# The seam between attention and feed-forward rebuilt: x side on pairs of tiles, other PSUM banks, another order of the gate/up products

## What was changed

Slots 12 to 15 still lay the x side over the attention, but now of two tiles at a time (pair 0 there, pair 1 from slot 14 to 17, pairs 2 and 3 from slot 17 to 21): each instruction of the x side covers 512 columns instead of 256, by tables that say in which slot each step of a pair stands. The tensor `xc` is gone, the shift works in place. PSUM banks: gate/up of even tiles stays in banks 0 to 2, that of odd tiles goes from 3 to 5 to 5 to 7; the transposes of h have banks 3 and the upper half of 4, y the lower half of 4, and for the last three tiles the second part of the transposes has a bank of gate/up. The first part of the transposes of h has four chunks of 128 instead of three. Gate/up is computed in the order 0, 1, 2 of its banks, and Silu waits for the gate's banks alone. Gate/up 0 and 1 stand around the last numerators of the attention in slot 16. The transposes of h of T come after gate/up T+2 instead of T+1, the down product of T in step T+3 instead of T+2, so there is one step more in all (T from 0 to 10, and the x side of pair 0 outside it). On VectorE slots 16 and 17 have a list of their own, `seam`.

```diff
 LAST_SLOT = FFN_SLOT + OWN + 3
+X_NORM_IN = {12: 0, 14: 1, 17: 2, 18: 3}
+X_SHIFT_IN = {12: 0, 15: 1, 17: 2, 19: 3}
+X_SCALE_IN = {13: 0, 16: 1, 18: 2, 20: 3}
+X_ABS_IN = {14: 0, 16: 1, 18: 2, 20: 3}
+X_ROUND_IN = {14: 0, 17: 1, 19: 2, 21: 3}
...
         NX, NH = D // BLK, FF // BLK
-        FA = FC // 2
+        FA = 4
         ha, h, hv = sb("f_ha", [P, 2, FC * P]), sb("f_h", [P, 2, FF]), sb("f_hv", [P, 2, FF])
         hs = sb("f_hs", [P, FF])
-        f_xn, xc, h2 = sb("f_xn", [P, 2, D]), sb("f_xc", [P, 2, D]), sb("f_h2", [P, 4, D])
-        xv, xa, xs, xq = sb("f_xv", [P, 2, D]), sb("f_xa", [P, 2, D]), sb("f_xs", [P, D]), sb("f_xq", [P, 2, D])
-        xqTH, xqTL = (sb(n, [P, 2, DC, P], F32R) for n in ("f_xqTH", "f_xqTL"))
-        xmax, xsc, xnsc, xr = (sb(n, [P, 4, NX]) for n in ("f_xmax", "f_xsc", "f_xnsc", "f_xr"))
+        f_xn, h2 = sb("f_xn", [P, 2 * D]), sb("f_h2", [P, 2, 2 * D])
+        xv, xa, xs, xq = (sb(n, [P, 2 * D]) for n in ("f_xv", "f_xa", "f_xs", "f_xq"))
+        xqTH, xqTL = (sb(n, [P, 2, DC, 2, P], F32R) for n in ("f_xqTH", "f_xqTL"))
+        xmax, xsc, xnsc, xr = (sb(n, [P, 2, 2 * NX]) for n in ("f_xmax", "f_xsc", "f_xnsc", "f_xr"))
         hmax, hsc, hnsc, hr = (sb(n, [P, 4, NH]) for n in ("f_hmax", "f_hsc", "f_hnsc", "f_hr"))
 
 
@@ -226,12 +237,13 @@
         numT = banks[:, 4, :].rearrange("p (j n) -> p j n", j=SETS)
         numer = banks[:, 4, :].rearrange("p (h e) -> p h e", e=RW)
         state_sum = banks[:, 5, 0:HEADS * VE].rearrange("p (c h e) -> p c h e", c=DC, e=VE)
-        gu_ps = [banks[:, 3 * p:3 * p + 3].rearrange("p b n -> p (b n)") for p in range(2)]
-        xT_ps = [banks[:, 3 * p, 0:D].rearrange("p (c n) -> p c n", c=DC) for p in range(2)]
-        hTb_ps = [banks[:, 3 * p + 1, 0:(FC - FA) * P] for p in range(2)]
-        hTa_ps, y_ps = banks[:, 6, 0:FA * P], banks[:, 7, 0:D]
+        GU_BANK = (0, 5)
+        gu_ps = [banks[:, b:b + 3].rearrange("p b n -> p (b n)") for b in GU_BANK]
+        hTa_ps, y_ps = banks[:, 3, 0:FA * P], banks[:, 4, 0:D]
+        HTB_AT = {T: (4, D) for T in range(OWN - 3)} | {OWN - 3: (0, 0), OWN - 2: (5, 0), OWN - 1: (0, 0)}
+        hTb_ps = [banks[:, b, lo:lo + (FC - FA) * P] for b, lo in (HTB_AT[T] for T in range(OWN))]
         qa_ps = banks[:, 4, :]
-        ha_ps = [gu_ps[p][:, 1024 - FA * P:1024 - FA * P + FF] for p in range(2)]
+        ha_ps = [gu_ps[p][:, 512:512 + FF] for p in range(2)]
 
...
+            def x_shift(k):
+                pool.wait_ge(F["xn"], 2 * k + 2)
+                after(pool, F["xv"], k - 1)
+                two = h2[:, k % 2, :].rearrange("p (t d) -> p t d", t=2)
+                nc.gpsimd.tensor_tensor(two, f_xn[:].rearrange("p (t d) -> p t d", t=2),
+                                        cb_row[:].unsqueeze(1).broadcast_to([P, 2, D]), ALU.mult).then_inc(F["xc"], 1)
+                pool.wait_ge(F["xc"], k + 1)
+                nc.gpsimd.tensor_tensor(two, two, sb_row[:].unsqueeze(1).broadcast_to([P, 2, D]), ALU.add).then_inc(F["h2"], 1)
+
+            def x_divide(k):
+                pool.wait_ge(F["xr"], k + 1)
+                after(pool, F["xs"], k)
+                nc.gpsimd.tensor_tensor(blocks(xv[:]), blocks(h2[:, k % 2, :]), per_block(xr[:, k % 2, :], 2 * NX),
+                                        ALU.mult).then_inc(F["xv"], 1)
+                nc.gpsimd.tensor_scalar(xnsc[:, k % 2, :], xmax[:, k % 2, :], -SIX, -TINY, ALU.mult, ALU.min).then_inc(F["xnsc"], 1)
+
+            def x_scale(k):
+                pool.wait_ge(F["xqn"], k + 1)
+                after(pool, F["xT"], k)
+                pool.wait_ge(F["xnsc"], k + 1)
+                nc.gpsimd.tensor_tensor(blocks(xq[:]), blocks(xa[:]), per_block(xnsc[:, k % 2, :], 2 * NX),
+                                        ALU.mult).then_inc(F["xq"], 1)
+
+            def h_scale(T):
+                p, t = T % 2, T % 4
...
+                pool.wait_ge(F["hnsc"], T + 1)
+                for n, (lo, hi) in enumerate(pieces(T)):
+                    pool.wait_ge(F["hqn"], made(T, n))
+                    nc.gpsimd.tensor_tensor(blocks(ha[:, p, lo:hi]), blocks(ha[:, p, lo:hi]),
+                                            per_block(hnsc[:, t, lo // BLK:hi // BLK], (hi - lo) // BLK),
+                                            ALU.mult).then_inc(F["hq"], 1)
+
+            def h_divide(T):
+                for n, (lo, hi) in enumerate(pieces(T)):
+                    pool.wait_ge(F["hr"], made(T, n))
+                    after(pool, F["hs"], made(T - 2))
+                    nc.gpsimd.tensor_tensor(blocks(hv[:, T % 2, lo:hi]), blocks(h[:, T % 2, lo:hi]),
+                                            per_block(hr[:, T % 4, lo // BLK:hi // BLK], (hi - lo) // BLK),
+                                            ALU.mult).then_inc(F["hv"], 1)
+
+            def feed_forward(s):
+                T = s - FFN_SLOT
+                early = s < TILES
+                if s in X_SCALE_IN:
+                    x_divide(X_SCALE_IN[s])
+                if s in X_ROUND_IN and not early:
+                    x_scale(X_ROUND_IN[s])
+                if 0 <= T - 1 < OWN:
+                    h_scale(T - 1)
+                if s in X_SHIFT_IN:
+                    x_shift(X_SHIFT_IN[s])
+                if s in X_ROUND_IN and early:
+                    x_scale(X_ROUND_IN[s])
+                if 0 <= T < OWN:
+                    h_divide(T)
 
             constants()
...
+            def feed_forward(s):
+                T = s - FFN_SLOT
+                if T == 0:
+                    gate_activated(0)
+                    merged_transposed(s - 2)
+                if s in X_ABS_IN and s <= FFN_SLOT:
+                    x_abs(X_ABS_IN[s])
+                if T == 0:
+                    numerators_copied(s - 1)
+                if 0 <= T - 3 < OWN:
+                    h_high(T - 3)
+                if 0 <= T - 1 < OWN:
+                    h_abs(T - 1)
+                if s in X_ABS_IN and s > FFN_SLOT:
+                    x_abs(X_ABS_IN[s])
+                if T == 1:
+                    x_norm(X_NORM_IN[s])
+                if 0 < T < OWN:
+                    gate_activated(T)
+                if s in X_TRANSPOSE_IN and T > 0:
+                    x_high(X_TRANSPOSE_IN[s])
+                if T == 1:
+                    merged_transposed(s - 2)
+                if s in X_NORM_IN and T != 1:
+                    x_norm(X_NORM_IN[s])
 
             loads()
             condition()
...
+            def x_transposes(k):
+                if k == 0:
+                    b = take(BANK[("xT",)], (F["xTL"], 1))
+                else:
+                    b = xT_of(k)
+                    pe.wait_ge(F["h"], made(2 * k - 2))
+                pe.wait_ge(F["xq"], k + 1)
+                for ch in range(DC):
+                    for j in range(2):
+                        last = nc.tensor.transpose(b[:, (2 * ch + j) * P:(2 * ch + j + 1) * P],
+                                                   xq[:, j * D + ch * P:j * D + (ch + 1) * P], ident[:])
+                last.then_inc(F["xT"], 1)
+
             def attention(s):
                 g, jobs = front_jobs(s)
                 own = is_own(s)
...
-            def feed_forward(T):
-                def there(ahead):
-                    return 0 <= T + ahead < OWN
-                if there(0):
-                    p = T % 2
+            def gate_up(T, parts):
+                p = T % 2
+                base = GU_BANK[p]
+                if 0 in parts:
                     if T < 2:
-                        for bank in range(3 * p, 3 * p + 3):
+                        for bank in range(base, base + 3):
                             take(bank, None)
                     if T == 0:
                         pe.wait_ge(W["guL_ready"], GU_JOBS)
-                        pe.wait_ge(W["wdL_ready"], WD_JOBS)
-                    pe.wait_ge(F["xTL"], T + 1)
-                    for piece in (0, 2, 1):
...
+            def hidden_transposes(T):
+                p = T % 2
+                if T == 0:
+                    pe.wait_ge(F["pad"], 1)
+                    for bank in (3, 4):
+                        take(bank, None)
+                pe.wait_ge(F["hq"], made(T, 0))
+                after(pe, F["hqTLa"], T)
+                for f in range(FA):
+                    last = nc.tensor.transpose(hTa_ps[:, f * P:(f + 1) * P], ha[:, p, f * P:(f + 1) * P], ident[:])
+                last.then_inc(F["hTa"], 1)
+                pe.wait_ge(F["hq"], made(T))
+                after(pe, F["hqTLb"], T)
+                if HTB_AT[T][0] == 4:
+                    after(pe, F["out"], T)
+                else:
+                    pe.wait_ge(F["sg"], min(T + 2, OWN))
+                for f in range(FA, FC):
+                    last = nc.tensor.transpose(hTb_ps[T][:, (f - FA) * P:(f - FA + 1) * P], ha[:, p, f * P:(f + 1) * P], ident[:])
+                last.then_inc(F["hTb"], 1)
+
+            def down(T):
+                p = T % 2
```

(166 more changed lines are left out.)

405 lines of the change are left out of this document (172 added, 233 removed).

## The program it belongs to

```python
x = x + ga * attention(layernorm(x) * (1 + ca) + sa)      # linear attention, 16 heads, D = 256
h = layernorm(x) * (1 + cb) + sb

def fp4_linear(x, w):                                     # blocks of 16 along the last dim
    return einsum('bsk,nk->bsn', fp4_quant_dequant(x), fp4_quant_dequant(w))

gate = fp4_linear(h, w_gate)                              # 256 -> 704
up = fp4_linear(h, w_up)                                  # 256 -> 704
x = x + gb * fp4_linear(silu(gate) * up, w_down)          # 704 -> 256
```

## The kernel as it stood

| | before |
|---|---|
| median of 3 runs (range) | 195.38 us (195.28 to 195.68) |
| span of the profiled execution's slowest core | 193.1 us |
| spans of the 8 cores | 188.1 to 193.1 us |
| mean granted TensorE clock, of the 8 cores | 0.973 to 1.000 |
| PE (TensorE) busy | 172.0 us (89%) |
| DVE (VectorE) busy | 140.1 us (73%) |
| POOL (GpSimd) busy | 113.3 us (59%) |
| ACT (ScalarE) busy | 101.3 us (52%) |

### Its profile

How to read it: one execution, slowest core, us unless ns; L and a number is a source line. 1 busy time by engine, 2 the same in 40 slices (tenths; PEclk the granted TensorE clock), 3 DMA queues, 4 the chain that set the end, 5 groups by cost and what they waited for, 6 DMA issues and landing times.

```text
span 193.1 us, 3469 instructions; the slowest of 8 cores (188.1 to 193.1 us)
## 1 busy us (share of the span) xinstructions
PE 172.0 (89%) x1197; PEld 130.8 (68%) x1197; DVE 140.1 (73%) x349; ACT 101.3 (52%) x205; POOL 113.3 (59%) x160
## 2 busy tenths in 40 slices
PE   2989889999969998999989989698599999999784
PEld 2973555644757854578868868565488887888663
DVE  0479898873778672475877887797598899867871
ACT  2226979789868674362756365415134534333420
POOL 5397462698277846032474897568586876443540
PEclk9999999999996999999999999969969999999999
DMA  5999950000000000000000000000000000000010
GB/s 104 249 301 305 329 194 8 0 0 2 0 0 3 0 3 0 0 3 2 0 5 0 3 0 3 0 0 0 0 2 31 2 27 27 3 27 27 0 54 31
DMA packets 6677, 8.43 MB, mean 44 GB/s; under 512 B 514, under 2 KB 5506, under 8 KB 6660
## 3 DMA queue, kind: packets, MB, share of 16 engines
q1 hardware_dynamic: 6512, 8.19, 14.2%
q10 hardware_dynamic: 148, 0.01, 0.1%
HBM read 7.16 MB, written 1.05 MB: 42 GB/s over the span
## 4 chain that ended last, share of the span: by engine, by line
PE 48%; DVE 22%; ACT 10%; issue 9%; POOL 6%; DMA 3%; ACTq 0%; POOLq 0%; DVEq 0%
PE banks L985 14%; PE banks L1008 7%; PE banks L844 4%; PE banks L871 4%; PE banks L958 3%; DMA brow<-kv_bias 3%; PE banks L896 3%; PE banks L887 2%; ACT ex L617 2%; PE banks L919 2%; ACT ex L622 2%; DVE f_h L1295 2%; DVE f_hmax L1302 2%; POOL rstd L371 2%; ACT f_h L704 2%
## 5 line engine op out<-in xcount | busy, mean ns | idle before, releaser
L985 PE MATMUL banks<-guH,f_xqTH 128*128 128x512 f32 (+1 forms) x48 | 19.4, 404 | 3.2 <-DVE hqTL L1254 2.2
L427 POOL TENSOR_SCALAR_AFFINE_SELECT sT<-sT 128x1024 f32<-128x1024 f32 x8 | 8.8, 1095 | 18.1 <-ACT sT L657 18.0
L985 PE MATMUL banks<-guH,f_xqTL 128*128 128x512 f32 (+1 forms) x48 | 18.9, 393 | 0.0
L985 PE MATMUL banks<-guL,f_xqTH 128*128 128x512 f32 (+1 forms) x48 | 18.8, 391 | 0.0
L1008 PE MATMUL banks<-wdH,hqTH 128*128 128x256 f32 (+1 forms) x48 | 15.6, 324 | 1.8 <-DVE hqTL L1251 1.8
L813 PE MATMUL banks<-wqkv,hT 128*128 128x512 f32 x32 | 15.6, 609 | 1.2 <-ACT banks L599 0.9
L844 PE MATMUL banks<-hT,wqkv 128*128 128x512 f32 x32 | 15.1, 605 | 1.0 <-DVE phiT L1161 0.9
L460 POOL TENSOR_TENSOR f_ha<-f_ha,f_hnsc 128x704 f32<-128x704 f32 (+2 forms) x10 | 11.4, 1149 | 7.3 <-DVE f_ha L1288 7.0
L473 POOL TENSOR_TENSOR f_hv<-f_h,f_hr 128x704 f32<-128x704 f32 (+2 forms) x10 | 11.5, 1149 | 7.2 <-DVE f_hr L1308 7.2
L704 ACT ACTIVATE f_h<-banks 128x704 f32<-128x704 f32 x8 | 6.1, 758 | 17.3 <-PE banks L985 17.3
L1161 DVE SCALAR_TENSOR_TENSOR phiT<-banks,bqk,ex 128x512 f32<-128x512 f32 x8 | 6.0, 751 | 11.6 <-ACT ex L622 11.6
(11 more groups left out here) (172 smaller groups left out, 508.5 us busy)
## 6 DMA issues: line engine op xcount, KB each, us to landing
phiT<-x_first SPq DMA_DIRECT2D x2, 512.0 KB, 8.1
X<-x_own SPq DMA_DIRECT2D x2, 512.0 KB, 11.9
wmod_sb<-wmod SPq DMA_DIRECT2D x1, 1024.0 KB, 13.0
out<-X SPq DMA_DIRECT2D x8, 128.0 KB, 1.7
raw_d<-w_down SPq DMA_DIRECT2D x1, 704.0 KB, 11.4
raw_gu<-w_gate SPq DMA_DIRECT2D x1, 640.0 KB, 10.6
raw_gu<-w_up SPq DMA_DIRECT2D x1, 640.0 KB, 10.9
wmod_sb<-wmod SPq DMA_DIRECT2D x1, 512.0 KB, 7.8
```

The lines of the kernel that those rows point to most:

```text
L427: nc.gpsimd.affine_select(out=b, in_=b, compare_op=ALU.is_ge, fill=0.0, base=0, pattern=[[0, HPC], [1, P]], channel_multiplier=-1).then_in ...
L985: last = nc.tensor.matmul(banks[:, 3 * p + piece, 0:w], x[:, p, kc, :], g[:, kc, lo:lo + w], start=(n == 0), stop=(n == len(products) - 1))
```

## Forecast, written ahead of the run

TensorE was taken to bound the feed-forward. Tail 2 us, seam 3 us of idle and 1 us of clock, less 0.5 us for new waits, made 5.5 us: 189.9 us predicted, range 186.8 to 193.8 us.

## On the chip

The kernel now needs 3.7% more time.

| | before | after |
|---|---|---|
| median (runs) | 195.33 us (4) | 201.77 us (4) |
| range | 193.31 to 195.68 us | 201.15 to 203.34 us |
| ratio to the kernel before, 95% interval | | 1.0372 [1.0302, 1.0443] |
| profiled execution: own time / span of the slowest core | 193.1 us span | 201.81 us / 200.1 us span |
| spans of the 8 cores | 188.1 to 193.1 us | 197.1 to 200.1 us |

The page of the kernel after (core 7, the slowest): the busy times, and from the 40 slices the rows of TensorE and of its granted clock in tenths.

The account below looks back on a forecast made before the run.

Parts of the forecast that it names:

- The change leaves nearly all of that arithmetic.: Feed-forward on TensorE: arithmetic nearly all stays (gate/up 3.84 us, down product 2.34 us), so only idle and lower-clock time can be won.
- The seam: Around gate/up 0 and 1 and the last numerators: 3 us of TensorE idle time and 1 us of clock won.
- 0.5 us in the sum: Taken off for new waits: VectorE's seam list before the last normalisation and pair 1's low part, and h transposes awaiting y's add.
- The clock term: Second gate/up took 5.62 us instead of 3.84 at mean granted clock 0.78; 1 us of that 1.8 us to be won.
- The tail: End of the kernel: 2 us back, the last tile's chain running under one more down product and set of transposes.
- The x side on 512 columns: Wider x-side instructions on VectorE: saves roughly 1 us of VectorE time a pair, with the new waits against it.
- The strongest way to a slower kernel: VectorE falls behind at the seam, waits lower the clock, y's add holds transposes 1 us a step: 197.9 us; slower 0.10.

## Review

### Why the prediction was wrong

The forecast was 5.5 us faster; the kernel became 6.4 us slower. On one core, counted from slot 12, the loss is 7.0 us. TensorE's idle time changed by only 1.1 us of it. The main cause is that TensorE became busier by 5.9 us with the same 1197 matmuls: 3.1 us by the new order of the matmuls in the down product, and some 2.8 us (the rest of the 5.9) by time at 1.2 GHz behind new waits. The first is shown: with the matmuls of 64 rows kept together, and nothing else altered, the kernel went from 3.72% to 2.13% slower, 3.1 us. The second is bounded by the granted clock: 0.95 over 17.4 us and 0.86 over 17.3 us between gate/up 0 and gate/up 4, which is 0.05 x 17.4 + 0.14 x 17.3 = 3.3 us if TensorE had been busy all the time; before, that core had 1.00 there. With the 64 rows together the core was still busy for 3.0 us more than before.

That the lower clock hangs on the new waits is shown too. The wait of 2.5 us for the last normalisation stood in six of the kernels run, and on all 48 of their cores the clock fell to 1.2 GHz within 2 us of its end. In the four kernels in which VectorE's list was reordered, so that this wait went away, it fell there on none of 32 cores, but later, at the waits that came next (4.1 us in one piece where only that list was reordered). The wait of 2.1 us for x pair 0 was followed by 3.4 us at 1.2 GHz on 16 of 48 cores, and on none of 32 where the transposes of that pair stood later.

- **"The change leaves nearly all of that arithmetic."** True of the count, wrong of the time, and the step that failed most plainly. The down product was priced at the 2.34 us of the trace before; it took 2.72 us. The diff showed the new order (high parts of chunks 4 and 5, then low parts) and the last chunk's 64 rows; in the trace before, one down product has a start-to-start of 0.21 us instead of 0.12 where the 64 rows begin and again where they end. Two such changes more, in each of 8 products, were there to be read.
- **The seam was to give 3 us of idle time and 1 us of clock.** From gate/up 0 to gate/up 4 TensorE was idle for 6.2 us before (3.9 and 2.3) and 5.9 us after (3.5 and 2.4), and ahead of gate/up 0 it was idle for 1.8 us more. Gate/up 0 moved up by 1.7 us, gate/up 4 came 1.3 us later. The waits came where the change put a new item at the head of TensorE's list: 2.1 us for x pair 0 in slot 15, 2.5 us for the last normalisation behind both roundings of h 0, 2.3 us for x pair 2. They were given 0.5 us in the sum.
- **The clock term had the wrong sign.** It was read from the slowest core's second gate/up (5.62 us). That core was one of two with such a stretch behind slot 12; six had none, so a typical core had nothing to win there. The device time is that of the slowest core, and for it there was something: in 21 of 27 timed executions of the kernel before, the slowest core had a mean clock of 0.965 to 0.974 and a span of 192.6 to 194.8 us; in the other six the longest span was 191.3 to 192.1 us. What the term missed is that the change made such stretches on every core, 6.8 us at 1.2 GHz between gate/up 0 and gate/up 4. The Trainium skill, "TensorE: Matmul & The Clock Gate", section "Why this matters for your kernels", advises against long idle gaps between bursts of matmuls. The traces agree in kind, but the clock fell here behind waits shorter than those it warns of, 2.1 to 2.5 us. The kernel before had 6.2 us of idle in the same part on six cores at a clock of 1.00, in waits of 1.7 us at most, so the amount of idle alone did not tell.
- **The tail was to give back 2 us.** The later lag was to fill the last tile's chain with a down product and a set of transposes. Behind gate/up 7 TensorE took 15.8 us instead of 11.6: 3.15 us is the moved work, 4 x 0.39 us the order of its matmuls, and only 0.5 us of idle was filled (2.2 to 1.7 us). What had been a wait for the chain became waits for the copies between transposes and product: twice 0.56 us, and 0.59 us for an add. Moved work is paid for only if what stood behind it moves up, and gate/up 4 did not.
- **Why gate/up 4 did not move up.** Reordering VectorE's seam list brought gate/up 2 forward by 2.8 us and gate/up 4 not at all; rounding x pair 2 earlier brought its transposes forward by 1.2 us and gate/up 4 not at all. Taking 2.6 us of work off VectorE brought it 1.2 us forward on core 0, 0.8 us by the median of the eight. So the order of the lists was not what held it; the amount of VectorE's work in the chain of h and x was part of it. With the 64 rows together, the one down product ahead of it became shorter and brought it 0.4 us forward. The rest is open. The prediction had VectorE's busy time beside the sum, but let TensorE's waits shrink as if nothing else needed the time.
- **The x side on 512 columns** worked: 14.6 instead of 17.4 us of VectorE time from slot 12 on, 0.7 us a pair (1 us was forecast). It bought nothing on the path.
- **The strongest way to a slower kernel** was the right picture: waits for the last normalisation and pair 2 in turn, and a lower clock behind them. It was mis-sized in its last term (the add of y held the transposes by about 0.2 us in a full step, not 1 us) and was given one chance in ten.

With the 64 rows together, x pair 0 transposed late and the seam list reordered, the kernel took 197.55 us, 1.4% more than before: of the loss 4.5 us came back, 2.7 us did not. What is left on core 0 is 1.8 us of idle time and 1.9 us of busy time, with one stretch at 1.2 GHz. Putting the lag back as well was tried and did not recover it, in a form that had a wait of its own.

### What to carry to other kernels

- When a diff reorders matmuls, look at the row counts of neighbours: here each change between 128 and 64 rows cost about 0.2 us, and keeping the short chunk in one piece was worth 3.1 us of 202.
- Work that a later lag moves to the end is a loss unless the products ahead of it start earlier; find first what sets their start, by taking work off the suspected engine and not by reordering alone.
- An item put at the head of an in-order list must be ready when it is reached: three early items cost 2.1, 2.5 and 2.3 us. Read clock terms from several cores and ask of each new wait whether it brings one: here the slowest core had two stretches at 1.2 GHz and six had none, and after the change all had them.

### What was not expected of the hardware

- The change of row count in the sequence of matmuls: starts 0.21 to 0.22 us apart instead of 0.12 around the change, and 0.31 us where two changes follow on each other.
- The same sum of idle time did different things to the clock. The kernel before had 3.9 us of idle between gate/up 0 and 2 and kept 2.4 GHz on six cores; the changed one had 3.5 us there and fell to 1.2 GHz for 3.4 us or more on every core. The pieces differ: on those six cores before no wait was longer than 1.7 us, after it was one of 2.5 us and one of 1.1 us. That is not all of it, as cores 5 and 6 before had much the same waits up to the point where they fell, and the wait of 2.1 us in slot 15 was followed by the lower clock on only 16 of 48 cores. What decides there is left open.
- In the run with the three edits and the lag back, cores 0, 1, 4 and 5 were granted less than 2.4 GHz for tens of microseconds without any idle time, for the first time in these runs; on core 0, with TensorE busy for all of these 28 us, the windows view has a granted clock of 0.81:

```profile
152.00:180.00 28.00, 28.00 (x149) 24.30 (x148) 22.51 (x40) 9.17 (x16) 16.13 (x16) 0.81 0.06 20
```

There, matmuls of 512 columns followed each other after 0.26 us instead of 0.23. The Trainium skill, "TensorE: Matmul & The Clock Gate", section "Seeing it yourself", tells of a limiter that takes a whole die to 13/16 of the clock (0.8125). The level agrees with the 0.81; but here two cores of each die had it and their neighbours did not.
